# Clearing only the capped rows of the routed-token buffer, on eight cores

### Which function is being tuned?

```
h = layernorm(x) * (1 + ca) + sa
x = x + ga * TTT(h)                 # per token: W -= LR * outer(g, k); out = W @ q + b
h = layernorm(x) * (1 + cb) + sb
scores = softmax(h @ router_w); top 2 of 8 experts
routed = sum over e of combine[:, e] * (silu(h @ gate_w[e]) * (h @ up_w[e])) @ down_w[e]
shared = (silu(h @ shared_gate_w) * (h @ shared_up_w)) @ shared_down_w
x = x + gb * (shared + routed)
```

### What does the change do?

The schedule holds four clears in place of eight, those under the caps; on role 0 the steps at stages 1 to 4, place 5, go, and on role 1 the steps at stages 5 to 8. The four semaphores of the other clears and GpSimd's waits on them go too.

```diff
-            if (s, i) in (((0, 5), (0, 6), (0, 7), (1, 0), (1, 5), (2, 5), (3, 5), (4, 5)) if own(0) else
-                          [(n + 1, 6) for n in range(8)]):
+            if (s, i) in (((0, 5), (0, 6), (0, 7), (1, 0)) if own(0) else [(n + 1, 6) for n in range(4)]):
                 zeros = sum(step[0] == "zero" for step in out + sum(fill, []))
                 fill[i] += [("zero", zeros)]
...
-        hx_zeroed, beyond_zeroed = sem("hx_zeroed"), [sem(f"beyond_zeroed{j}") for j in range(4)]
+        hx_zeroed = sem("hx_zeroed")
...
                         i = arg[0]
-                        lo, step_, ne, n, done = ((2 * i * CAP, CAP, 2, CAP, hx_zeroed) if i < 4 else
-                                                  (OVB + OVC * (i - 4), REG - CAP, NE, OVC, beyond_zeroed[i - 4]))
-                        s_.dma_start(ap(d_hx, lo * D, [[ZR * D, n // ZR], [step_ * D, ne], [1, ZR * D]]),
-                                     ap(d_zero, 0, [[0, n // ZR], [0, ne], [1, ZR * D]])).then_inc(done, 16)
+                        s_.dma_start(ap(d_hx, 2 * i * CAP * D, [[ZR * D, CAP // ZR], [CAP * D, 2], [1, ZR * D]]),
+                                     ap(d_zero, 0, [[0, CAP // ZR], [0, 2], [1, ZR * D]])).then_inc(hx_zeroed, 16)
...
                     if step[1] == NPRE // 2:
                         g.wait_ge(hx_zeroed, 16 * 4)
-                    for j in range(4):
-
-                        if step[1] == NPRE // 2 + (CAP + OVC * j) // (2 * P):
-                            g.wait_ge(beyond_zeroed[j], 16)
```

### What did one profiled run look like?

The page is one execution under the profiler, slowest core; times in us unless marked ns, Lnnn a source line. Parts: engine busy times, 40 slices in busy tenths (PEclk is TensorE's granted clock), DMA queues, the critical chain, the costliest instruction groups (busy, mean ns, idle before and its releaser), DMA issues.

```text
span 1518.3 us, 22604 instructions; the slowest of 8 cores (1497.0 to 1518.3 us)
## 1 busy us (share of the span) xinstructions
PE 1362.7 (90%) x8207; PEld 747.3 (49%) x8207; DVE 693.6 (46%) x1166; ACT 390.0 (26%) x627; POOL 111.3 (7%) x124
## 2 busy tenths in 40 slices
PE   1656659999899899979999999999999999999997
PEld 0323324554444445534444666666666666444454
DVE  4446762854656647634333522222222222236775
ACT  2131223544435345433111212221221121111010
POOL 0000000101101011101100000000000000012220
PEclk9997879999999999989999999999999999999999
DMA  9886429676676522392962769989999996567663
GB/s 222 217 242 200 166 96 248 192 228 158 175 229 166 174 77 91 103 258 57 259 164 84 191 165 197 224 156 192 203 178 167 220 191 118 98 239 276 224 219 114
DMA packets 89739, 272.50 MB, mean 179 GB/s; under 512 B 7818, under 2 KB 7946, under 8 KB 83980
## 3 DMA queue, kind: packets, MB, share of 16 engines
q0 software_dynamic: 44624, 102.26, 35.1%
q1 hardware_dynamic: 33858, 117.98, 22.9%
q10 hardware_dynamic: 11130, 50.61, 12.0%
HBM read 277.14 MB, written 100.66 MB: 249 GB/s over the span
## 4 chain that ended last, share of the span: by engine, by line
PE 74%; DMA 14%; DVE 7%; issue 3%; ACT 1%; POOL 0%; DVEq 0%; ACTq 0%; POOLq 0%; SPq 0%
PE u L975 11%; PE up L949 9%; PE gate L949 9%; PE prep L714 7%; PE gate L941 7%; PE up L941 7%; PE prep L975 6%; DMA xb<-x 3%; PE u L873 2%; DMA ygb<-yx,sl 2%; DMA rw_bf<-rw 2%; DMA w0u<-suw 2%; DMA WT<-w0T 2%; PE up L805 2%; PE up L838 2%
## 5 line engine op out<-in xcount | busy, mean ns | idle before, releaser
L1483 DVE TENSOR_TENSOR act<-up,sgb 128x640 bf16<-128x640 f32 x64 | 52.8, 825 | 223.3 <-PE up L949 223.3
L1134 ACT ACTIVATE sgb<-gate 128x512 bf16<-128x512 f32 (+1 forms) x80 | 44.3, 554 | 292.1 <-PE gate L941 289.2
L1480 DVE TENSOR_TENSOR act<-up,sgb 128x512 bf16<-128x512 f32 (+1 forms) x80 | 50.9, 638 | 149.2 <-PE up L941 140.1
L1136 ACT ACTIVATE sgb<-gate 128x640 bf16<-128x640 f32 x64 | 45.1, 704 | 250.3 <-PE gate L949 250.3
L975 PE MATMUL u<-w1d,act 128*128 128x512 bf16 x408 | 94.6, 382 | 2.1 <-DVE tmpy L1491 2.1
L975 PE MATMUL u<-w0d,act 128*128 128x512 bf16 x408 | 93.8, 379 | 0.0
L873 PE MATMUL u<-Gsb,Ktk 128*128 128x512 bf16 x256 | 71.3, 395 | 23.8 <-DVE WT L1355 23.7
L714 PE MATMUL prep<-hft,s_thQ 128*128 128x512 bf16 (+1 forms) x320 | 72.0, 376 | 15.3 <-DVE b_f L1347 11.4
L1355 DVE TENSOR_TENSOR WT<-WT,u 128x512 f32<-128x512 f32 x128 | 81.6, 679 | 7.3 <-PE u L873 7.1
L1672 POOL DMA_INDIRECT hx<-h2m,sl x36 | 40.3, 1119 | 512.8 <-DVE sl L1463 366.2
L949 PE MATMUL up<-hfe,w1u 128*128 128x320 bf16 x512 | 74.8, 299 | 0.0
(11 more groups left out here) (257 smaller groups left out, 2207.0 us busy)
## 6 DMA issues: line engine op xcount, KB each, us to landing
hx<-zero ACTq DMA_DIRECT2D x4, 6656.0 KB
yx<-ring SPq DMA_DIRECT2D x40, 512.0 KB, 8.3
rowstg<-wmod SPq DMA_DIRECT2D x16, 1024.0 KB, 5.6
hx<-zero ACTq DMA_DIRECT2D x4, 2560.0 KB, 24.4
hxb<-hx ACTq DMA_DIRECT2D x8, 1280.0 KB, 20.9
x2b<-x SPq DMA_DIRECT2D x18, 512.0 KB, 5.6
x2s<-x2b SPq DMA_DIRECT2D x18, 512.0 KB, 7.0
ring<-x2s SPq DMA_DIRECT2D x18, 512.0 KB, 9.0
```

The costliest lines, as they stand in the source:

```text
L1134: s_.activation(sgb[n % 2][:, 0:COLS[k]], R[n % 2][:, 0:COLS[k]], AF.Silu).then_inc(a_g2, 1)
L1136: s_.activation(ap(sgb[n % 2], 0, [[ACW, P], [HC, 2], [1, HC]]), ap(gate2, 0, [[1024, P], [512, 2], [1, HC]]), AF.Silu).then_inc(a_g2, 1)
L1480: v.tensor_mul(act[k % 2][:, fj * ACW:fj * ACW + COLS[k]], R[2 + n % 2][:, 0:COLS[k]], sgb[n % 2][:, 0:COLS[k]]).then_inc(v_act, 1)
L1483: v.tensor_mul(ap(act[k % 2], fj * ACW, [[DT * ACW, P], [HC, 2], [1, HC]]), ap(up2, 0, [[1024, P], [512, 2], [1, HC]]), ap(sgb[n % 2], 0, ...
```

### How fast was the old version?

| what | value |
|---|---|
| median of 3 runs | 1521.46 us (1514.8 to 1536.48) |
| profiled execution, its own time | 1520.1 us |
| its span, slowest core (core 0) | 1518.3 us |
| even cores 0, 2, 4, 6 | 1518.3, 1510.9, 1510.1, 1512.9 us |
| odd cores 1, 3, 5, 7 | 1499.9, 1497.7, 1497.0, 1499.3 us |
| granted clock, even / odd cores | 0.965 to 0.969 / 0.988 to 0.994 |
| TensorE busy (core 0) | 1362.7 us, 90% |
| VectorE, ScalarE busy | 693.6 us, 390.0 us |
| moved by DMA | 272.50 MB, mean 179 GB/s |
| written to HBM | 100.66 MB |

### What happened to the run time?

Change in run time: -0.48%.

| | before | after |
|---|---|---|
| median, 20 runs each, us | 1519.18 | 1512.2 |
| ratio, 95% interval | | 0.9952 [0.9933, 0.9970] |
| profiled execution, its own time, us | 1520.1 | 1513.58 |
| spans of the even cores 0, 2, 4, 6 in it, us | 1518.3, 1510.9, 1510.1, 1512.9 | 1502.6, 1510.5, 1503.5, 1511.8 |
| spans of the odd cores 1, 3, 5, 7, us | 1499.9, 1497.7, 1497.0, 1499.3 | 1501.9, 1489.2, 1495.7, 1490.3 |

The kernel is faster by 0.3 to 0.7 per cent, about 7 us, where 2 us were forecast.

The account below looks back on a forecast made before the run. It took TensorE to bound the recurrent stages of core 0, the slowest core; four clears at about 0.4 us gave a gain of 1.6 us, 4 us at most, and a forecast of 1519.5 us, between 1512 and 1527 us.

Parts of the forecast that it names:

- the clears' issue slots and GpSimd's waits: Core 0: dropped semaphore waits cost nothing; issuing four clears on ScalarE, 0.79 us each, costs 3.2 us at most.
- The chance of a loss through the clock: Strongest opposite case: 200 us more at clock 0.78 instead of 0.97 costs some 39 us, 1560 us; slower by over 2%: 0.01.
- the odd cores don't set the time: Whole kernel: the odd cores end some 10 to 20 us earlier, so they do not set the time.
- the stages there are bound by TensorE: Core 0, 350 to 450 us: TensorE is busy 93.9 per cent at clock 0.97, so it bounds the stages.
- that exception: Recurrent part of core 0: unwritten bytes matter only if they delay x loads or ScalarE casts; about 0.4 us per clear.
- the sum: Recurrent part of core 0: four clears at about 0.4 us give 1.6 us, 4 us at most with shorter x waits.

### Why was the prediction wrong?

**The main cause.** The kernel became faster by 0.3 to 0.7 per cent because, in stages 3 and 5 of the recurrence on the even cores (a stage is 256 tokens), a load of 512 KB of x no longer runs beside a clear, a transfer that writes 6.8 MB of zeros to HBM. With the clears that load took 10.4 to 11.7 us. VectorE, which takes its work in order, stood 4.2 and 4.0 us on it (core 0, stages 3 and 5), TensorE then stood 4.5 and 4.7 us for the bias that VectorE still owed, and after that it ran at the lower of its two clocks for its next matmuls (eight in 3.57 us, against 1.89 in the kernel after). That is 6 us in each of the two stages, 12.4 us in all, in the mean of the four even cores' profiles. Shown by three runs: with all clears kept but shrunk to 64 KB the two stages were 62 us long in place of 68; with all the clears at full size but two issued at other places they were 62 us too, and the kernel took 0.9929 [0.9904, 0.9955] of the time before, at least as good as dropping them; with the clears kept in the even stages and dropped everywhere else, on the neighbours as well, they were again 62 us.

**The neighbour is part of the cause.** An even core's clear alone is through in about 30 us, before the load of x that is issued 35 us behind it. Beside the clears of the odd neighbour it takes 45 to 50 us and is still in flight. Dropping only the neighbours' clears gave 62.1 to 63.4 and 61.9 to 62.8 us for the two stages, with the even cores' own traffic unchanged; dropping only the even cores' gave 62.1 us and 61.9 on three of four, 65.5 and 61.9 on the fourth, where the neighbour's clear was issued 4.4 us ahead of the load and the load took 7.76 us. Either side removed ends the collision in most cases. The Trainium skill, "HBM Reference", section "Specifications (TRN2)", says that two cores of a domain share its bandwidth; the 45 to 50 against 30 us agree with the cores being coupled, and the runs don't show at which point of the path they are, nor that it is the bandwidth that runs out. The Trainium skill, "DMA: Bandwidth & Descriptors", section "Queues, rings and completion order", has each DMA engine take turns between its queues, one packet at a time; that is how a load can wait on a transfer of another queue, and the load's 10.4 us beside the clear agree with it.

**Point by point.** That the clears' issue slots and GpSimd's waits cost nothing that matters held: the run with shrunk clears kept them all and was as fast, at 0.9940 [0.9893, 0.9986] of the time before. Taking them out goes with a loss at the end of the kernel, told below, that the prediction had no term for. The chance of a loss through the clock, a longer stretch at its low level, did not come: core 0 was granted 0.80 between 150 and 250 us where it was 0.78, and 1.00 between 350 and 450 us where it was 0.97. That the odd cores don't set the time held in 15 of 17 executions. That the stages there are bound by TensorE, so that written bytes lie off its path unless they delay a load of x, was right, and the exception is what happened.

The step that failed is the pricing of that exception, where a clear was priced by setting a stage with a clear against one that was taken to have none: "Stage 3, with a clear that goes, thus lasts 68.17 us, and stage 5, which has none as the last is issued before 483.23, lasts 67.80 us ... So a clear is worth about 0.4 us". Stage 5 was no clean control. The clear issued at 476.3 us still moved 1.79 MB between 510 and 520 us, and the load of x issued at 511.68 us took 10.54 us. Both stages held the same damage of 6 us, so their difference of 0.37 us says nothing of a clear: in the kernel after, where neither has one, they still differ by 0.22 us (62.13 and 61.91). The profile already held the warning: the chain of core 0 had two loads of xb, the buffer for x, of over 10 us in just those stages (10.36 and 10.54 us). And the clears of 6656 KB had no time to landing; the one that the profile prints is that of the smaller clears:

```profile
hx<-zero ACTq DMA_DIRECT2D x4, 6656.0 KB
...
hx<-zero ACTq DMA_DIRECT2D x4, 2560.0 KB, 24.4
```

With that control the sum came out at 1.6 us, 4 at most, against some 7 us measured, and the forecast of 1519.5 us lay 7.3 us above the median of 1512.2, which is at the lower edge of the range. Of these, 2.3 us come from the time it started at, 1521.46 us as the median of three runs, where twenty gave 1519.18. The sum took the written bytes that go as 26.6 MB; by the profile it is 27.3, and nothing hangs on it.

**Why 12.4 us became 7.** The time of a run is that of its slowest core. On one chip the kernel before had its even cores at 1515.6 us in the mean of 17 executions and its slowest core at 1518.7, only 3 us above; on a second one 1509.0 and 1514.5. The kernel after had its even cores at 1503.2 us in the mean of 17 executions and its slowest at 1509.2, 6 us above. The odd cores were at 1495.6 us in the mean, and one of them was the slowest in only 2 of the 17; the slowest even core was at 1508.9. So it is the spread among the even cores that eats a part of the gain.

Another part is given back at the very end, on all four even cores. GpSimd gathers the experts' rows there, and VectorE waits for the last of them. The last two gathers of core 4 in the kernel before (start us, us, what, idle before it):

```profile
1471.76 0.94 POOL L1708 DMA_INDIRECT ygb<-yx,sl  x1 [12.44 <-DVE ring L1534]
1473.00 0.94 POOL L1708 DMA_INDIRECT ygb<-yx,sl  x1 [0.30 <-issue]
```

and in the kernel after:

```profile
1459.60 1.86 POOL L1701 DMA_INDIRECT ygb<-yx,sl  x1 [13.43 <-issue]
1461.76 1.08 POOL L1701 DMA_INDIRECT ygb<-yx,sl  x1 [0.30 <-issue]
```

The last gather but one took 1.85 or 1.86 us on all four even cores, where it took 0.93 or 0.94. TensorE waits for VectorE in turn, and its matmuls behind that wait are slower: the next eight took 1.28 to 1.87 us on the four even cores against 1.03 before, and the clock of core 4 was 0.52 between 1470 and 1476 us against 1.00 at the same place before. From the first sum that VectorE makes of these last rows to the end took 38.2 to 38.8 us before and 41.4 to 44.1 us after, 3.9 us more in the mean of the even cores. With the clears dropped on the even cores alone this gather took the same 1.85 to 1.86 us and the stretch 40.7 to 43.2. In the five kernels whose even cores still issue some or all of these clears, shrunk or moved ones among them, this gather took 0.93 or 0.94 us on all twenty even cores, and the stretch 38.1 to 39.9 us on all but one (42.9). So the slow end goes with taking the clears and GpSimd's waits for them out of the even cores' program altogether, in one profiled execution of each kernel; what makes the gather slower the runs don't show.

Some cores gave more back. Core 6 passed the end of stage 6 12.1 us earlier (582.91 against 595.02 us) and began to gather the experts' rows 13.1 us earlier, but ended only 1.1 us earlier. Its VectorE, from 1320 us on, waited for these transfers in the kernel after:

```profile
DVE zb L1531 <- DMA ygb<-yx,sl: 11.2, 4, 5.3
DVE zb L1531 <- DMA zb<-x2s: 5.1, 1, 5.1
```

and in the kernel before:

```profile
DVE zb L1534 <- DMA ygb<-yx,sl: 9.1, 6, 3.3
```

The stretch from the first gather to the end took 170.8 to 180.5 us on the four even cores, against 165.8 to 169.0 before; the slow last gathers are in it. Whether the other loads now meet the neighbour's traffic, as the clears did, was not tried. On core 2 another load of x in stage 1 took 14.57 us beside the clears under the caps, which both kernels have; it cost 8 us there. In the profiled executions of the other kernels it shows on some cores and not on others, and one execution each can't say whether the change makes it more frequent. What spreads the cores stays open. With it stays open most of why dropping the even cores' clears alone lowered their mean span by 8 us but the time by next to nothing (0.9992 [0.9966, 1.0018]): the two stages gave some 12 us there too, the slow end took 3.2 of them back, and the slowest core lay 9.5 us above the even cores' mean, against 3 before.

### What carries over to other kernels?

A stage is a clean control for the cost of a transfer only if the transfer is not in flight in it: look at the traffic of its queue in that stretch, not at where it was issued, and treat a transfer without a landing time as unknown rather than as the median of smaller ones. When two stages are equally long, ask first whether both are ill: the length of each single load on the chain (over 10 us here, against 3.3 and 7.0 us for the two in stages 0 and 1 of the same chain) shows it without a control. A large transfer that nobody waits for need not be dropped; here it was enough to issue it where no short load is needed soon. And compare the stages behind the edited ones too: here the last gathers of the kernel became slower, over 900 us behind the last step that was changed.

### What did the runs show of the hardware?

- Two cores' background writes slow each other: 6.8 MB took 45 to 50 us beside the neighbour's clears and about 30 us without them. A load of 512 KB took 7.76 us where a neighbour's clear, and none of its own core, was under way, and 4.2 to 4.5 us on two other cores of that run.
- A stall of 4.2 us on VectorE cost 6 us: TensorE's wait was 4.5 us, and the matmuls after it ran at half the clock, 0.50 granted between 404 and 408 us, which cost another 1.8 us.
- Two clears of 6.8 MB issued 6.3 us apart were through some 58 us after the first was issued, so on one core they shared the rate of a single clear (30 us) and did not get worse beside each other.
- The same gather of GpSimd, the last but one of the kernel, took 0.93 or 0.94 us on the 24 even cores of six kernels and 1.85 to 1.86 us on the eight even cores of the two kernels whose even cores issue no later clears and have no waits for them.
